# Tree feed-forward's sorted block by chunks with bf16 spreads of three-part weights, and SyncE taking the sixteenth pick of every fourth tile

**Profile.** How to read it: one execution, slowest core, us unless ns; L and a number is a source line. 1 busy time by engine, 2 the same in 40 slices (tenths; PEclk the granted TensorE clock), 3 DMA queues, 4 the chain that set the end, 5 groups by cost and what they waited for, 6 DMA issues and landing times. The chain is left out here.

```text
span 3842.0 us, 62933 instructions
## 1 busy us (share of the span) xinstructions
PE 3037.2 (79%) x16470; PEld 2306.3 (60%) x16471; DVE 1958.4 (51%) x7499; ACT 1448.0 (38%) x4400; POOL 2058.3 (54%) x2244
## 2 busy tenths in 40 slices
PE   8799668487799777877877887887787787788777
PEld 3343344246355476676666676666677666667666
DVE  6756413567133565455545555546545545554553
ACT  0266212110143344444444444444444444444443
POOL 0000011213100777777777777777777777777774
PEclk9999788669899888889988988988988889998889
DMA  4221025026532433333333333333333333333332
GB/s 147 98 87 45 18 82 187 25 77 186 175 100 88 141 104 107 108 106 108 107 107 108 107 107 107 109 106 108 108 108 106 107 107 108 107 107 107 107 107 72
DMA packets 206888, 403.99 MB, mean 105 GB/s; under 512 B 49851, under 2 KB 102083, under 8 KB 203972
## 3 DMA queue, kind: packets, MB, share of 16 engines
q0 software_dynamic: 102272, 276.05, 25.1%
q1 hardware_dynamic: 83524, 114.49, 9.2%
q10 hardware_dynamic: 20736, 9.45, 0.9%
HBM read 392.84 MB, written 6.95 MB: 104 GB/s over the span
## 5 line engine op out<-in xcount | busy, mean ns | idle before, releaser
L1768 POOL DMA_INDIRECT table_rows<-in_tables,row_i x2024 | 1924.0, 951 | 668.4 <-issue 611.1
L2180 PE MATMUL psum<-pick_diag,table_rows 128*128 128x128 f32 x4048 | 822.5, 287 | 6.6 <-DMA table_rows<-in_tables,row_i 6.6
L2182 PE MATMUL psum<-table_rows,pick_diag 128*128 128x128 f32 x4048 | 817.9, 285 | 0.0
L2180 PEld LDWEIGHTS psum<-pick_diag,table_rows 128*128 128x128 f32 x4048 | 655.4, 204 | 7.8 <-DMA table_rows<-in_tables,row_i 7.7
L2182 PEld LDWEIGHTS psum<-table_rows,pick_diag 128*128 128x128 f32 x4048 | 651.2, 203 | 0.0
L2251 ACT ACTIVATE pick_diag<-ident,w 128x128 f32<-128x128 f32 x2064 | 630.3, 390 | 0.7 <-PEq L1869 0.7
L2203 PE MATMUL psum<-ring,kv 128*128 128x128 f32 x2238 | 422.0, 367 | 218.7 <-ACT ring L2260 218.7
L2203 PEld LDWEIGHTS psum<-ring,kv 128*128 128x128 f32 x2238 | 392.0, 273 | 253.2 <-ACT ring L2260 253.2
L2310 DVE TENSOR_TENSOR r<-r 128x1 f32<-128x1 f32 x123 | 19.9, 161 | 855.0 <-PE psum L2206 855.0
L2165 PE MATMUL psum<-kv,ring 128*128 128x512 f32 (+3 forms) x648 | 279.6, 564 | 82.1 <-ACT kv L2245 69.6
L2198 PE MATMUL psum<-ident,ring 128*128 128x128 f32 x1119 | 170.1, 290 | 155.6 <-ACT ring L2260 153.9
(11 more groups left out here) (528 smaller groups left out, 4529.5 us busy)
## 6 DMA issues: line engine op xcount, KB each, us to landing
ring<-in_adjT SPq DMA_DIRECT2D x80, 1024.0 KB, 5.2
late_rows<-in_tables SPq DMA_DIRECT2D x3072, 1.0 KB
table_rows<-in_tables,row_i POOLq DMA_INDIRECT x2024
ring<-in_fff_w ACTq DMA_DIRECT2D x144, 64.0 KB, 2.3
ring<-in_fff_w SPq DMA_DIRECT2D x144, 64.0 KB, 2.3
ring<-in_fff_w POOLq DMA_DIRECT2D x96, 64.0 KB, 2.7
ew<-in_moe_w SPq DMA_DIRECT2D x8, 514.0 KB, 3.9
l_ew<-in_l_ew SPq DMA_DIRECT2D x1, 1536.0 KB
```

Source lines behind the costliest of these rows:

```text
L1768: pool.indirect_dma_start(rows[:, t % SLOTS, k, :], None, io["tables"], bass.IndirectOffsetOnAxis(ap=row_i[:, t % (2 * SLOTS), k:k + 1], a ...
L2180: pe.matmul(bank[4][:, 2 * KEYS:2 * KEYS + P], row[:, 0:P], diag[:, c % 2, k, :], start=(k == 0), stop=(k == TOP - 1))
L2182: ins = pe.matmul(bank[4][:, 2 * KEYS + P:2 * KEYS + 2 * P], diag[:, c % 2, k, :], row[:, P:2 * P], start=False, stop=(k == TOP - 1), skip ...
```

**Timings so far.**

| | us |
|---|---|
| median of 3 runs (3843.97 to 3847.09) | 3845.18 |
| the profiled execution | 3843.56 |
| its span | 3842.0 |
| from 775 to 826 us: PE / DVE / ACT busy of 51.00 | 49.68 / 26.39 / 13.19 |
| records of PE in that stretch | 59 |
| granted TensorE clock in that stretch | 0.50 |
| from 1290 to 3800 us: PE / DVE / ACT / GpSimd busy of 2510 | 1974.15 / 1320.05 / 1107.69 / 1894.60 |
| granted TensorE clock in that stretch | 0.89 |
| the copies to `kv` behind four of the shortest tiles' sums, four tiles apart, start at | 1998.97 and 2066.71 |

**Computes.**

```python
def _L1_ffn_ref(x, w1s, b1s, w2s, b2s):          # a tree of 255 nodes, 8 levels
    current = jnp.zeros((T,), dtype=jnp.int32)
    for _ in range(DEPTH + 1):
        all_nodes.append(current)
        score = jnp.einsum('td,td->t', flat_x, w1s[current]) + b1s[current]
        all_logits.append(score)
        choice = ((jnp.sign(score) + 1.0) / 2.0).astype(jnp.int32)
        current = current * 2 + choice + 1
    path_weights = jax.nn.gelu(jnp.abs(logits), approximate=False)
    for i in range(DEPTH + 1):
        t_i = jnp.einsum('td,tdo->to', flat_x, w2s[nodes_i]) + b2s[nodes_i]
        out = out + t_i * path_weights[:, i][:, None]

def _L3_ffn_ref(x, Wq_pk, pk_keys, Wq, keys_table, values_table, Wo):   # 8 heads
    kv_scores, indices = _pk(x, Wq_pk, pk_keys)   # 16 rows of 16384 for each token and head
    k = jnp.einsum('bnhk,bnhkd->bnhd', kv_scores, keys_table[ind])
    v = jnp.einsum('bnhk,bnhkd->bnhd', kv_scores, values_table[ind])
    attn = softmax(causal(q k^T));  return (attn v) @ Wo
```

**Patch.** In the tree part the path weights are written as three bf16 parts whose sum gives the float32 weight, and the node numbers of all 8 levels as bf16, 32 bf16 values in the 16 floats behind the features. The sorted block loads and works the tokens chunk by chunk; for each chunk and level one bf16 matmul spreads the weight (a selector with three ones adds the parts) and one spreads the node's number, which ScalarE copies to `node`. Before, a float32 matmul spread the leaf's number and one each of the levels, and VectorE shifted the leaf's number. The number of tiles whose sixteenth pick SyncE takes goes from 6 to 8 of each 32.

```diff
@@ -1144,6 +1144,10 @@
                 at = sb("fff_at", [P, NT, LEAVES], scope=s1)
                 leaf_sum = sb("leaf_sum", [P, LEAVES], scope=s1)
                 rank_f = sb("rank_f", [P, NT], scope=s1)
+                leaf_n = sb("leaf_n", [P, NT], scope=s1)
+                node_i = sb("node_i", [P, LEVELS, NT], I32, s1)
+                pw_rest = sb("pw_rest", [P, NT, LEVELS], scope=s1)
+                aux = rows[:, :, P:RW].bitcast(BF16)
                 x_mm, ssq_set, rooted, row_cp, scored, step, path_done, g_in, g_out, cnt_done, w_set, wn_turned, wn_cp, iota_set, rank_set, ones_set = (
                     sem(f"fff_{k}", s1) for k in ("x_mm", "ssq_set", "rooted", "row_cp", "scored", "step", "path_done", "g_in", "g_out",
                                                   "cnt_done", "w_set", "wn_turned", "wn_cp", "iota_set", "rank_set", "ones_set"))
@@ -1205,7 +1209,6 @@
                     link = Chain(dve, step)
                     dve.tensor_copy(tri_b[:, :], tri[:, :]).then_inc(ones_set, 1)
                     dve.tensor_copy(ones_b[:, :], ones[:, :]).then_inc(ones_set, 1)
-                    dve.memset(rows[:, :, P + LEVELS + 1:RW], 0.0)
                     dve.memset(on[:, :, 0:1], 1.0)
                     for q in range(4):
                         four = slice(4 * q, 4 * q + 4)
@@ -1232,7 +1235,12 @@
                     dve.wait_ge(iota_set, 2)
                     link(dve.tensor_copy(leaf_f[:, :], leaf_i[:, :]))
                     link(dve.tensor_tensor(at[:, :, :], leaf_hot, leaf_f[:, :].unsqueeze(1).broadcast_to([P, NT, LEAVES]), ALU.mult))
-                    link(dve.tensor_reduce(rows[:, :, P + LEVELS], at[:, :, :], AX, ALU.add))
+                    link(dve.tensor_reduce(leaf_n[:, :], at[:, :, :], AX, ALU.add))
+                    link(dve.tensor_copy(node_i[:, LEVELS - 1, :], leaf_n[:, :]))
+                    for l in range(LEVELS - 1):
+                        ins = dve.tensor_scalar(node_i[:, l, :], node_i[:, LEVELS - 1, :], LEVELS - 1 - l, None, ALU.logical_shift_right)
+                    link(ins)
+                    dve.tensor_copy(aux[:, :, 3 * LEVELS:4 * LEVELS], node_i[:, :, :].rearrange("p l t -> p t l"))
 
                     dve.wait_ge(cnt_done, 1)
                     link(dve.tensor_tensor_scan(leaf_sum[:, :], ones[:, :], bank[4][:, 0:LEAVES], 0.0, ALU.mult, ALU.add))
@@ -1245,7 +1253,11 @@
                     link(dve.tensor_tensor(at[:, :, :], at[:, :, :], leaf_hot, ALU.mult))
                     link(dve.tensor_reduce(rank_f[:, :], at[:, :, :], AX, ALU.add))
                     dve.wait_ge(g_out, 1)
-                    dve.tensor_copy(rows[:, :, P:P + LEVELS], pw[:, :, :])
+                    link(dve.tensor_copy(aux[:, :, 0:LEVELS], pw[:, :, :]))
+                    link(dve.tensor_tensor(pw_rest[:, :, :], pw[:, :, :], aux[:, :, 0:LEVELS], ALU.subtract))
+                    link(dve.tensor_copy(aux[:, :, LEVELS:2 * LEVELS], pw_rest[:, :, :]))
+                    link(dve.tensor_tensor(pw_rest[:, :, :], pw_rest[:, :, :], aux[:, :, LEVELS:2 * LEVELS], ALU.subtract))
+                    dve.tensor_copy(aux[:, :, 2 * LEVELS:3 * LEVELS], pw_rest[:, :, :])
                     dve.tensor_scalar(rank[:, :], rank_f[:, :], 1.0, None, ALU.subtract).then_inc(rank_set, 1)
 
                     for l in range(LEVELS):
@@ -1274,11 +1286,13 @@
                 srt = sb("srt", [P, NT, RW], scope=s2)
                 xsT = hT
 
-                leaf_b = ring[:, 0, :].bitcast(I32)
-                shifted = ring[:, 1:3, :].bitcast(I32)
-                auxT = ring[0:9, 3, :]
-                sel = sb("sel", [9, 9, P], scope=s2)
-                leaf_t = sb("leaf_t", [NT, LEVELS + 1], scope=s2)
+                AUX = 4 * LEVELS
+                ident_b = ring[:, 0, 0:P // 2].bitcast(BF16)
+                auxT = ring[0:AUX, 3, 0:N // 2].bitcast(BF16)
+                sel = sb("sel", [AUX, 2 * LEVELS, P], BF16, s2)
+                which = sb("which", [AUX, 2 * LEVELS], scope=s2)
+                leaf_t = sb("leaf_t", [NT, RW - P], scope=s2)
+                first_leaf = sb("first_leaf", [NT, 1], scope=s2)
                 reach_i = sb("reach_i", [NT, NP], I32, s2)
                 reach = sb("reach", [NT, NP], scope=s2)
                 skip0 = off_diag[0:NT, :]
@@ -1288,15 +1302,19 @@
                 add_n = sb("add_n", [1, NP], I32, s2)
                 t128 = sb("t128", [1, NP], scope=s2)
                 tmp = t128
-                rows_in, leaf_in, turned, aux_turned, cp, aux_cp, io_set, step, reach_set, tile_mm, spread, used_b, sh_set, sh_used, leaf_set = (
-                    sem(f"srt_{k}", s2) for k in ("rows_in", "leaf_in", "turned", "aux_turned", "cp", "aux_cp", "io_set", "step", "reach_set",
-                                                  "tile_mm", "spread", "used_b", "sh_set", "sh_used", "leaf_set"))
+                leaf_in, turned, aux_turned, cp, aux_cp, io_set, consts, step, reach_set, tile_mm, tile_read, spread, used_b, node_mm, node_cp = (
+                    sem(f"srt_{k}", s2) for k in ("leaf_in", "turned", "aux_turned", "cp", "aux_cp", "io_set", "consts", "step", "reach_set",
+                                                  "tile_mm", "tile_read", "spread", "used_b", "node_mm", "node_cp"))
+                rows_in = [sem(f"srt_rows_in{q}", s2) for q in range(4)]
 
                 @block.sync
                 def _(sp):
-                    sp.dma_start(leaf_t[:, :], t_sorted.rearrange("(t p) c -> t p c", p=P)[:, 0, P:P + LEVELS + 1]).then_inc(leaf_in, 16)
-                    sp.dma_start(srt[:, :, :], t_sorted.rearrange("(t p) c -> p t c", p=P)).then_inc(rows_in, 16)
-                    sp.wait_ge(rows_in, 16)
+                    tiles = t_sorted.rearrange("(t p) c -> p t c", p=P)
+                    sp.dma_start(leaf_t[:, :], t_sorted.rearrange("(t p) c -> t p c", p=P)[:, 0, P:RW]).then_inc(leaf_in, 16)
+                    for q in range(4):
+                        sp.dma_start(srt[:, 4 * q:4 * q + 4, :], tiles[:, 4 * q:4 * q + 4, :]).then_inc(rows_in[q], 16)
+                    for q in range(4):
+                        sp.wait_ge(rows_in[q], 16)
 
                 @block.gpsimd
                 def _(pool):
@@ -1309,71 +1327,80 @@
                         pool.iota(add_x[:, at], [[0, PAIRS[l]]], base=l * N, channel_multiplier=0).then_inc(io_set, 1)
                         pool.iota(add_n[:, at], [[0, PAIRS[l]]], base=2 ** l - 1, channel_multiplier=0).then_inc(io_set, 1)
 
+                def node_bank(g):
+                    return bank[7 if g % 2 == 0 else 3]
+
                 @block.tensor
                 def _(pe):
-                    pe.wait_ge(rows_in, 16)
-                    for i in range(NT):
-                        ins = pe.transpose(bank[i // 4][:, (i % 4) * P:(i % 4 + 1) * P], srt[:, i, 0:P], ident[:, :])
-                        if i % 4 == 3:
-                            ins.then_inc(turned, 1)
-                        ins = pe.transpose(bank[4 + i // 4][0:9, (i % 4) * P:(i % 4 + 1) * P], srt[:, i, P:P + 9], ident[:, :])
-                        if i % 4 == 3:
-                            ins.then_inc(aux_turned, 1)
                     pe.wait_ge(reach_set, 1)
-                    pe.wait_ge(cp, 1)
-                    pe.matmul(bank[0][:, 0:NP], skip0[:, :], reach[:, :], start=True, stop=True).then_inc(tile_mm, 1)
-                    pe.wait_ge(aux_cp, 4)
-                    pe.wait_ge(io_set, 4 * LEVELS + 1)
-                    for g in range(4 * 9):
-                        l = 8 if g < 4 else g // 4 - 1
-                        if g >= 4:
-                            pe.wait_ge(used_b, g - 3)
-                        pe.matmul(bank[4 + g % 4][:, :], sel[:, l, :], auxT[:, (g % 4) * CW:(g % 4 + 1) * CW],
-                                  start=True, stop=True).then_inc(spread, 1)
+                    pe.matmul(bank[3][:, 0:NP], skip0[:, :], reach[:, :], start=True, stop=True).then_inc(tile_mm, 1)
+                    pe.wait_ge(consts, 3)
+                    for q in range(4):
+                        pe.wait_ge(rows_in[q], 16)
+                        if q >= 1:
+                            pe.wait_ge(aux_cp, q)
+                        for i in range(4):
+                            ins = pe.matmul(bank[2][0:AUX, i * P:(i + 1) * P], srt[:, 4 * q + i, P:RW].bitcast(BF16), ident_b[:, :],
+                                            start=True, stop=True)
+                        ins.then_inc(aux_turned, 1)
+                        if q >= 2:
+                            pe.wait_ge(cp, q - 1)
+                        for i in range(4):
+                            ins = pe.transpose(bank[q % 2][:, i * P:(i + 1) * P], srt[:, 4 * q + i, 0:P], ident[:, :])
+                        ins.then_inc(turned, 1)
+                        pe.wait_ge(aux_cp, q + 1)
+                        for l in range(LEVELS):
+                            g = q * LEVELS + l
+                            if g >= 3:
```

(61 more changed lines are left out.)

**After the run.** The kernel after takes 3801.05 us (median of 4 runs, 3794.79 to 3803.02) where the kernel before takes 3844.57 us (4 runs, 3838.52 to 3847.09). The profiled execution of after took 3799.99 us, with a span of 3798.4 us and a mean granted clock of 0.889.

A forecast was written before the change was run, and what follows sets the result against it. TensorE was taken to bound the sorted block, and GpSimd's issue, with TensorE's chain as long, the last stage. 3845 - 25 (sorted block, net) - 4 (picks) = 3816 us, range 3806 to 3830.

The forecast's parts named there:

- the step of the sorted block: Sorted block: two bf16 matmuls at 0.43 us each make a step of about 0.86 us, over VectorE's 0.69 us.
- The first multiply: Sorted block: VectorE's first multiply starts near 760 us, since the tile counts are now worked out first.
- The added work ahead of the scatter: Ahead of the scatter: VectorE gets about fourteen small dependent operations, near 2.5 us, all on the path.
- the borders between chunks: Sorted block: three chunk borders of about 2.7 us each for turning and copying add 8 us.
- the part was put at -25: Sorted block with the added work ahead of the scatter: 28 us less, 2.5 us more, net about -25 us.
- at most 6.6 us can come back: Last stage: TensorE waits only 6.6 us for fetched rows, which caps the gain from 8 fewer GpSimd picks; counted -4 us.
- SyncE's denser schedule fits: Last stage: a SyncE pick takes about 67 us, four shortest tiles 68 us; perhaps a few microseconds more waiting.
- The feared case: Last stage: SyncE falls behind, all 32 picks hold TensorE 4.0 us, 128 us instead of 25.7, about 3922 us; slower 0.03.

**Why the prediction was right in the spreads and wrong in two terms.**

**The main cause.** TensorE spreads small rows over 128 partitions in the sorted block and bounds it, at 1.2 GHz for nearly all of it. Before, 36 float32 spreads took two records each, 0.86 us a record but for the first nine (0.43 to 0.53 us apart, at a granted clock of 1.00), 58.0 us in all; after, 64 bf16 spreads follow each other 0.427 us apart, 27 us in all. The 32 multiplies on VectorE that wait for them took 51.5 us from first to last before, and 30.5 us after. Another 10.6 us of this block come from its new order: the first multiply starts 10.2 us behind the block's start instead of 20.8. Before, it came behind the turning of all 16 tiles, the spreads of the leaf's number (from 765.1 us) and VectorE's copies and first shift of that number (767.9 to 771.6 us); after, only 4 tiles are turned ahead of it. With the sorted block changed alone the kernel took 3814.07 us against 3845.03, so this part is 31 of the 43.5 us. With the same block in float32 the kernel took 3887.64 us (one run): the multiplies then took 111 us from first to last, but the first still came 10.7 us behind the block's start. The Trainium skill, TensorE: Matmul & The Clock Gate, section "Wait — 56ns, not 53.3ns?", gives 426.7 ns for back-to-back matmuls of 512 columns while the array is cold; the trace agrees, with 0.427 us. In FP8 and Floating Point Precision, section "TensorE Precision Notes", the Trainium skill says that a true float32 matmul makes 4 passes through the array; the trace agrees, with 1.71 us for two records against 0.427 us, a ratio of 4.0.

The other part is GpSimd's queue. With two more of every 32 sixteenth picks moved to SyncE, and nothing else, the kernel took 3834.09 us against 3845.03, 10.9 us less.

**Right: the step of the sorted block.** A step of two bf16 matmuls was put at 0.86 us, from half of a float32 record, and measured 0.86 us. VectorE and ScalarE were said to fit inside it, and do. The first multiply was put near 760 us and started at 760.7 in the kernel after. The added work ahead of the scatter was put at 2.5 us. The stretch from the last residual sum to the block's start was 76.1 us before and 78.4 us after, and 78.5 in two more kernels with the new code; but of two more with the old code one had 76.2 and one 78.8, so the 2.3 us are no larger than the scatter.

**Wrong size: the borders between chunks.** They were put at about 2.7 us each, 8 us in all, for turning and copying the next chunk. At a border two multiplies in a row start 2.63 and 0.77 us behind the one ahead of them instead of 0.86 and 0.86, so a border costs 1.7 us, 5.1 us over the three. The forecast had added the bf16 turning, the float32 turning and ScalarE's copies in full, although in the trace the next spread starts when the small copy is done (767.52 us, 1.6 us after the turning began at 765.93), beside ScalarE's copy of the turned features. One more microsecond came at the block's start, and had no term: the first spread was at 759.0 us, ahead of the first multiply at 760.7, so the first five multiplies ran 0.60 us apart until they had caught up. These two are the 4 us by which the stretch of this part fell more than forecast: the part was put at -25, its stretch in the two traces is 29.4 us shorter.

**Wrong: "at most 6.6 us can come back" from GpSimd's queue.** The prediction took the time that TensorE was recorded waiting for fetched rows as the upper bound of what a shorter queue gives, and put -4 us. With the picks moved alone the gain was 10.9 us (interval 6 to 17), about what 8 picks of 1.25 us make; with the picks moved behind the new sorted block it was 13.0 us (3814.07 to 3801.05 us), with at least 7.1 us between any two runs. What sets the end is GpSimd's lead, the distance between the last fetch of a tile and the copy of its sums. It falls from 62 us at the first tile to a floor of about 5 us at eight of the last 32 tiles, and the last copy comes 13.6 us behind GpSimd's last fetch, 13.0 with the picks alone moved, whatever TensorE's wait records say. With 104 sixteenth picks left out of GpSimd's queue the kernel took 3830.15 us, 14.9 us less than before, so beyond some 15 us nothing is to be had there: the chain of TensorE and the engines around it, with 45.4 us of waits for SyncE's picks in it, is then the limit. Why the wait records came out smaller than the gain is known in part. The time did not all appear as waits: in the last 31 tiles the same matmuls kept TensorE busy 14.5 us longer before than with the queue relieved, at a granted clock of 0.89 against 0.91. What part of that the waits caused is open.

**Right: SyncE's denser schedule fits.** About 67 us a pick were set against 68 us for four of the shortest tiles, with a few microseconds more waiting expected. In the kernel after SyncE starts its picks as little as 66.9 us apart, and TensorE waited 28.0 us for 32 such picks where it had waited 25.7 us for 24. The feared case, every pick late by 4 us, did not come.

**Not forecast: scatter.** The two profiled runs differ by 2.5 us ahead of the change and by 4.1 us between the sorted block and the last stage. With the sorted block alone changed, this second stretch took 486.8 us against 484.9 before and 480.8 after, so it is no part of the gain.

**What to carry to other kernels.**

A one-hot spread of values was cheaper as one bf16 matmul of a value split in three bf16 parts, the selector holding three ones, than as a float32 matmul: 0.427 us against 1.71 us at the same clock. Where TensorE bounds the block, count its spreads at the clock that the block gets, and look at what the first of them has to wait for. To see what a producer that runs ahead is worth, don't sum the consumer's waits: follow the lead tile by tile, and ask whether it reaches its floor before the end. Here it did: the first 10 us taken from the producer's queue gave 10.9 us, and 130 us gave 15.

**What the runs showed that was not expected.**

Two queues of nearly equal length, 19.8 us a tile for GpSimd and 19.5 us for TensorE's chain, showed no wait of TensorE for GpSimd's rows over the first 97 tiles, because a lead of 62 us hid the difference; GpSimd then bound only in the last quarter. And a wait of 0.7 us stood in a tile that lasted 2.4 us longer than the same tile in a kernel without it. Most of the rest was work at a lower granted clock, 0.91 against 1.00 over the tile, and the slow part stood ahead of the wait. Leaving the sixteenth picks out of GpSimd's queue raised the waits for SyncE's picks from 25.7 to 45.4 us while the kernel got 15 us faster.
